# Windowed attention on TensorE: scores in 64-row tiles over plain keys, mixing in 64 x 64 tiles in two parts

## The edit

Keys are stored plainly in `k_t`, both heads of a pair in one copy by ScalarE, and VectorE's copies and their semaphores go. A score matmul has 64 rows (one head's features), 32 columns of weights and 64 columns of keys, and each side (even heads, odd heads) has its own PSUM bank; the mask is added by 8 matmuls of the same tiles instead of 2 wide ones. `scores` is one part now, waits for all query and key copies, and signals each side at its last matmul. The mixing reads the band in upper and lower 64 rows, only for the windows that those rows reach, in two parts: in `mix_near` the upper rows do pairs 0 to 3 and the lower rows pairs 4 to 7, in `mix` it is the other way round.

```diff
-        k_bd = sb("k_bd", [P, SEQS, PAIRS, SIDES, WINDOW + TOKENS])
+        k_t = sb("k_t", [P, SEQS, PAIRS, WINDOW + TOKENS])
...
-            def scores(u, half):
+            def scores(u):
...
-                pe.wait_ge(qk_ready[0][half], u + 1)
-                pe.wait_ge(qk_ready[1][half], u + 1)
-                pe.wait_ge(upper_keys_ready[half], u + 1)
+                for half in range(HALVES):
+                    pe.wait_ge(qk_ready[0][half], u + 1)
+                    pe.wait_ge(qk_ready[1][half], u + 1)
...
+                for w in range(TILE_WINDOWS):
+                    for side in range(SIDES):
+                        feats = slice(side * HEAD_DIM, (side + 1) * HEAD_DIM)
+                        mm(wide_ps[w * WINDOW:(w + 1) * WINDOW, side * CHUNK:(side + 1) * CHUNK],
+                           spread_b[feats, w * WINDOW:(w + 1) * WINDOW],
+                           mask_b[feats, 0 if tile == 0 else 1, :, :].rearrange("p h j -> p (h j)"),
+                           start=True, stop=False, skip_group_check=True)
+                for pair in range(PAIRS):
                     for w in range(TILE_WINDOWS):
                         at = tile * P + w * WINDOW
-                        last = mm(wide_ps[w * WINDOW:(w + 1) * WINDOW, pair * P:(pair + 1) * P],
-                                  q_t[:, u % 2, pair, w * WINDOW:(w + 1) * WINDOW],
-                                  k_bd[:, seq, pair, :, at:at + 2 * WINDOW],
-                                  start=False, stop=True, skip_group_check=True)
-                last.then_inc(scored[half], 1)
...
+                        for side in range(SIDES):
+                            feats = slice(side * HEAD_DIM, (side + 1) * HEAD_DIM)
+                            to = side * CHUNK + pair * 2 * WINDOW
+                            last = mm(wide_ps[w * WINDOW:(w + 1) * WINDOW, to:to + 2 * WINDOW],
+                                      q_t[feats, u % 2, pair, w * WINDOW:(w + 1) * WINDOW],
+                                      k_t[feats, seq, pair, at:at + 2 * WINDOW],
+                                      start=False, stop=True, skip_group_check=True)
+                            if pair == PAIRS - 1 and w == TILE_WINDOWS - 1:
+                                last.then_inc(scored[side], 1)
+
+            def mix_head(u, pair, side, rows):
...
+                own = v_sb[rows * HALF_ROWS:(rows + 1) * HALF_ROWS, SEQS - 1 - seq, tile, feats]
+                if rows == 0:
+                    windows = slice(0, TILE_WINDOWS - 1)
+                else:
+                    windows = slice(TILE_WINDOWS // 2, TILE_WINDOWS)
+                first = windows.start * WINDOW
+                last = mm(wide_ps[outs, pair * P + first:pair * P + windows.stop * WINDOW], own,
+                          band[rows * HALF_ROWS:(rows + 1) * HALF_ROWS, u % 2, windows, probs_of],
+                          start=pair == rows * CHUNK_PAIRS, stop=False, skip_group_check=True)
+                if rows == 1 and tile > 0:
+                    last = mm(wide_ps[outs, pair * P:pair * P + WINDOW],
+                              v_sb[HALF_ROWS:P, SEQS - 1 - seq, tile - 1, feats],
+                              band[HALF_ROWS:P, u % 2, TILE_WINDOWS, probs_of],
+                              start=False, stop=False, skip_group_check=True)
+                return last
+
+            def mix_phase(u, phase, done):
+
+                for i in range(CHUNK_PAIRS):
+                    lasts = [mix_head(u, (rows + phase) % 2 * CHUNK_PAIRS + i, side, rows)
+                             for side in range(SIDES) for rows in range(2)]
+                lasts[-2].then_inc(done, 1)
+                lasts[-1].then_inc(done, 1)
...
+            def mix(u):
+
+
+                pe.wait_ge(mixed_near, 2 * u + 2)
+                mix_phase(u, 1, mixed)
...
-                scores(step - 1, 0)
-                scores(step - 1, 1)
+                scores(step - 1)
                 ff_turn_back(step - 3)
                 ff_up(step - 3)
+                mix_near(step - 2)
+                turn_unit(step, 1, 1)
                 mix(step - 2)
-                turn_unit(step, 1, 1)
...
-                av(k_bd[0:HEAD_DIM, seq, pairs, 0, cols], turned_pairs[0:HEAD_DIM], ACT.Copy)\
-                    .then_inc(qk_ready[side][half], 1)
+                av(k_t[:, seq, pairs, cols], turned_pairs, ACT.Copy).then_inc(qk_ready[side][half], 1)
...
             def unit_step(step):
 
-                take_upper_keys(step - 1, 0)
                 turn_probs(step - 2)
...
                 ff_gate(step - 3)
-                take_upper_keys(step, 1)
                 ff_add(step - 3)
```

More of the change, by code:

```diff
@@ L242, in build @@
         v_projected, v_ready = sem("v_projected"), sem("v_ready")
-        upper_keys_ready, scored, maxed, lowered = (
-            [sem(f"{name}{half}") for half in range(HALVES)] for name in ("upper_keys_ready", "scored", "maxed", "lowered"))
+        scored, maxed, lowered = ([sem(f"{name}{side}") for side in range(SIDES)]
+                                  for name in ("scored", "maxed", "lowered"))
         exped, row_summed, inv_ready = sem("exped"), sem("row_summed"), sem("inv_ready")
@@ L247, in build @@
         band_ready = [sem(f"band_ready{i}") for i in range(2)]
-        mixed, att_ready, unified, attn_added = sem("mixed"), sem("att_ready"), sem("unified"), sem("attn_added")
+        mixed_near, mixed, att_ready, unified, attn_added = sem("mixed_near"), sem("mixed"), sem("att_ready"), sem("unified"), sem("attn_added")
         ff_shifted, ff_to_tokens = sem("ff_shifted"), sem("ff_to_tokens")
@@ L291, in loaded @@
             return 16 * (layer // 2 + 1)
-        ZEROED, MASK_STEPS, WARM_UPS = 9, 3, 21
+        ZEROED, MASK_STEPS, WARM_UPS = 6, 3, 21
         block = ctx.enter_context(nc.Block())
@@ L348, in spread_band @@
                 if u >= 2:
-                    sp.wait_ge(mixed, u - 1)
+                    sp.wait_ge(mixed, 2 * (u - 1))
                 else:
@@ L681, in turn_unit @@
                     pe.wait_ge(qk_ready[1][0], u + 1)
-                    pe.wait_ge(upper_keys_ready[0], u + 1)
                 elif side == 0:
@@ L688, in turn_unit @@
                     pe.wait_ge(qk_ready[1][1], u + 1)
-                    pe.wait_ge(upper_keys_ready[1], u + 1)
                 else:
@@ L698, in turn_unit @@
                 last.then_inc(turned[side][half], 1)
-            def scores(u, half):
+            def scores(u):
                 layer, tile, seq = place_of(u)
-                pe.wait_ge(qk_ready[0][half], u + 1)
-                pe.wait_ge(qk_ready[1][half], u + 1)
-                pe.wait_ge(upper_keys_ready[half], u + 1)
-                if u == 0 and half == 0:
+                for half in range(HALVES):
+                    pe.wait_ge(qk_ready[0][half], u + 1)
+                    pe.wait_ge(qk_ready[1][half], u + 1)
+                if u == 0:
@@ L709, in scores @@
                     pe.wait_ge(a_exped, 2 * A_ITEMS)
[L710 to L719, removed]
-                    pe.wait_ge(mask_ready, MASK_STEPS)
-                mm(wide_ps[:, half * CHUNK:(half + 1) * CHUNK], spread_b[0:2 * WINDOW, :],
-                   mask_b[0:2 * WINDOW, 0 if tile == 0 else 1, :, :].rearrange("p h j -> p (h j)"),
-                   start=True, stop=False, skip_group_check=True)
@@ L724, in scores @@
-                for pair in range(half * CHUNK_PAIRS, (half + 1) * CHUNK_PAIRS):
+                    pe.wait_ge(mask_ready, MASK_STEPS)
+                if u >= 2:
+                    pe.wait_ge(att_ready, u - 1)
+                elif u > 0:
+                    pe.wait_ge(lowered[0], u)
+                    pe.wait_ge(lowered[1], u)
+                for w in range(TILE_WINDOWS):
[5 more added lines that the diff above has]
+                           start=True, stop=False, skip_group_check=True)
@@ L733, in mix @@
-            def mix(u):
-                layer, tile, seq = place_of(u)
+                        for side in range(SIDES):
[7 more added lines that the diff above has]
+                                last.then_inc(scored[side], 1)
@@ new lines, in mix_head @@
+            def mix_head(u, pair, side, rows):
+                layer, tile, seq = place_of(u)
+                head = SIDES * pair + side
+                outs = slice(side * HEAD_DIM, (side + 1) * HEAD_DIM)
+                feats = slice(head * HEAD_DIM, (head + 1) * HEAD_DIM)
+                at = (side * PAIRS + pair) * WINDOW
+                probs_of = slice(at, at + WINDOW)
+                own = v_sb[rows * HALF_ROWS:(rows + 1) * HALF_ROWS, SEQS - 1 - seq, tile, feats]
[13 more added lines that the diff above has]
+                return last
@@ L738, in mix, with mix_near @@
+            def mix_phase(u, phase, done):
[4 more added lines that the diff above has]
+                lasts[-1].then_inc(done, 1)
+            def mix_near(u):
                 if u == 0:
@@ L751, in mix @@
```

(52 more changed lines are left out.)

## The program it belongs to

```python
def local_attention(q, k, v):                       # (b, heads, n, 64)
    bq, bk, bv = (t.reshape(b, h, n // 32, 32, d) for t in (q, k, v))
    bk2, bv2 = look(bk), look(bv)                   # the window before, and the own: 64 keys
    mask = (it < jb) | (it > jb + 32) | (jb == -1)
    sim = jnp.einsum('bhwie,bhwje->bhwij', bq, bk2) * 8.0
    attn = jax.nn.softmax(jnp.where(mask, -jnp.finfo(sim.dtype).max, sim), -1)
    return jnp.einsum('bhwij,bhwje->bhwie', attn, bv2).reshape(b, h, n, d)

x = attn_layer(shift_tokens(x), ...) + x            # l2 norm, rotary, local attention, @ Wo
x = ffn_layer(shift_tokens(x), ...) + x             # layer norm, @ W1, a * gelu(gate), @ W2
```

## The kernel as it stood

| quantity | value |
|---|---|
| time, median of 3 runs | 534.77 us (532.68 to 536.85) |
| span of the profiled execution, slowest core | 532.7 us |
| spans of the 8 cores | 529.3 to 532.7 us |
| mean granted TensorE clock, die 0 and die 1 | 0.994, 0.999 |
| TensorE matmuls busy | 481.9 us (90%) |
| VectorE busy | 432.7 us (81%) |
| GpSimd busy | 343.6 us (64%) |
| ScalarE busy | 334.1 us (63%) |
| upper-key copies on VectorE (L1839) | 48, 695 ns each |
| row maxima (L1849), 48 of them | first at 92.4 us, last at 497.8 us |

### Its profile

How to read it: one execution, slowest core, us unless ns; L and a number is a source line. 1 busy time by engine, 2 the same in 40 slices (tenths; PEclk the granted TensorE clock), 3 DMA queues, 4 the chain that set the end, 5 groups by cost and what they waited for, 6 DMA issues and landing times.

```text
span 532.7 us, 13191 instructions; the slowest of 8 cores (529.3 to 532.7 us)
## 1 busy us (share of the span) xinstructions
PE 481.9 (90%) x4865; PEld 339.4 (64%) x4865; DVE 432.7 (81%) x678; ACT 334.1 (63%) x574; POOL 343.6 (64%) x408
## 2 busy tenths in 40 slices
PE   7899987889999999999999999999999999989885
PEld 4555544457666666676666666766767667658674
DVE  4888698877997889889978888898788888986623
ACT  3356535366866776677667767776777577665543
POOL 9101367975776877777877668776788677757201
PEclk9999998999999999999999999999999999998999
DMA  8600220110143041141410611312404110110120
GB/s 207 198 2 1 50 80 2 32 45 11 26 105 100 11 113 37 41 131 35 113 45 3 165 39 36 87 36 48 149 11 123 36 25 17 36 41 2 36 50 10
DMA packets 25006, 31.08 MB, mean 58 GB/s; under 512 B 4720, under 2 KB 15728, under 8 KB 24944
## 3 DMA queue, kind: packets, MB, share of 16 engines
q1 hardware_dynamic: 24176, 29.53, 21.3%
q10 hardware_dynamic: 768, 0.72, 0.6%
HBM read 18.18 MB, written 0.26 MB: 35 GB/s over the span
## 4 chain that ended last, share of the span: by engine, by line
POOL 33%; issue 29%; DVE 12%; PE 5%; ACT 4%; SPq 1%; POOLq 0%; DVEq 0%; DMA 0%; ACTq 0%
POOL area L1448 15%; POOL area L1462 7%; DVE area L1825 5%; DVE area L1806 3%; POOL area L1456 2%; PE quad L648 2%; ACT ff_xn L1207 2%; POOL ff_rstd L1349 2%; DVE sumsq L1791 1%; POOL ff_var L1470 1%; POOL newton_b L1419 1%; POOL rnorm L1423 1%; POOL newton_a L1417 1%; POOL bounded L1404 1%; ACT guess L1126 1%
## 5 line engine op out<-in xcount | busy, mean ns | idle before, releaser
L1448 POOL TENSOR_TENSOR area<-area 128x1024 f32<-128x1024 f32 x48 | 113.6, 2366 | 42.5 <-DVE area L1825 40.8
L648 PE MATMUL quad<-w_qkv_sb,shifted 128*128 128x512 f32 x192 | 92.2, 604 | 2.7 <-DVE area L1825 1.5
L1456 POOL TENSOR_TENSOR area<-area,rnorm 128x1024 f32<-128x1024 f32 x48 | 91.5, 1908 | 3.3
L696 PEld LDWEIGHTS rest<-ident_f,area 128*128 128x128 f32 x384 | 43.9, 141 | 40.0 <-issue 27.0
L696 PE MATMUL rest<-ident_f,area 128*128 128x128 f32 x384 | 60.4, 280 | 7.0 <-ACT area L1140 2.3
L1462 POOL TENSOR_TENSOR area<-area,row_inv 128x1024 f32<-128x1024 f32 x24 | 45.7, 1902 | 30.2 <-DVE row_inv L1870 30.2
L1110 ACT ACTIVATE area<-quad 128x1024 f32<-128x1024 f32 x48 | 49.2, 1024 | 19.1 <-PE quad L648 18.6
L1791 DVE TENSOR_REDUCE sumsq<-area 128x16 f32<-128x1024 f32 x48 | 58.1, 1215 | 3.2 <-ACT area L1110 0.6
L1806 DVE TENSOR_TENSOR area<-quad,table 128x1024 f32<-128x1024 f32 x48 | 58.5, 1220 | 0.8 <-ACT area L1110 0.2
L758 PE MATMUL rest<-band,v_sb 128*64 128x128 f32 x768 | 57.6, 283 | 1.5 <-DMA band<-probs_t 1.5
L1825 DVE TENSOR_TENSOR area<-quad,table 128x1024 f32<-128x1024 f32 x48 | 58.3, 1215 | 0.1
(11 more groups left out here) (143 smaller groups left out, 902.1 us busy)
## 6 DMA issues: line engine op xcount, KB each, us to landing
band<-probs_t SPq DMA_DIRECT2D x170, 64.0 KB, 2.0
w_qkv_sb<-in_w_qkv SPq DMA_DIRECT2D x18, 512.0 KB, 7.9
w_o_sb<-in_w_o SPq DMA_DIRECT2D x6, 512.0 KB, 6.4
w_sb<-in_w SPq DMA_DIRECT2D x6, 341.0 KB, 6.7
w_sb<-in_w SPq DMA_DIRECT2D x6, 192.0 KB, 6.3
scales_sb<-in_scales SPq DMA_DIRECT2D x6, 128.0 KB, 5.3
band<-probs_t ACTq DMA_DIRECT2D x10, 64.0 KB, 2.2
area<-in_qk_pad SPq DMA_DIRECT2D x2, 256.0 KB, 4.6
```

The lines of the kernel that those rows point to most:

```text
L648: last = mm(unit_ps[side][:, i * CHUNK:(i + 1) * CHUNK], shifted[:, seq, tile * P:(tile + 1) * P], w_qkv_sb[:, layer % 2, at:at + CHUNK], ...
L696: last = mm(turn_ps[:, i * P:(i + 1) * P], rotated[:, u % 2, side, at:at + P], ident_f[:, :], start=True, stop=True, is_transpose=True)
L1448: tt(rotated[:, u % 2, side, :], rotated[:, u % 2, side, :], by_sin[:, side, :], ALU.add)\
L1456: tt(unit, unit, rnorm[:, side, :].unsqueeze(2).broadcast_to([P, HEADS, HEAD_DIM]), ALU.mult)\
```

## A guess before measuring

The prediction took a ring of waits through several engines as the bound. VectorE's added idling of 2.0 to 3.0 us less small gains, over some 20 exposed steps, gave about 36 us more: 571 us, range 547 to 592 us.

## On the chip

Slower: a run takes 12.4% more time than it did.

The kernel took 601.82 us (median of 4 runs, 598.42 to 614.54) against 534.15 us before: a ratio of 1.124 (95% interval 1.118 to 1.131), 67.7 us more. All eight cores lie between 586.0 and 602.2 us in the profiled execution, at a mean granted TensorE clock of 0.925 to 0.947; before it was 0.991 to 1.000.

The account below looks back on a forecast made before the run.

Parts of the forecast that it names:

- The ring of row sums, normalisation, projection, query copy, scores and maxima: Waits through several engines, closed by exponentials and feed-forward; claimed to set a step's length although TensorE is busy 90%.
- VectorE's key copies: 48 upper-key copies of 695 ns leave VectorE, mostly where it waits anyway; with shorter mixing, 0.1 to 0.3 us a step gained.
- The wait for the scores: All scores behind ScalarE's last query copy, 128 passes at 18 to 25 ns; VectorE idles 2.0 to 3.0 us more.
- The mixing: TensorE's mixing, claimed slightly shorter; a gain counted with the key copies as 0.1 to 0.3 us a step.
- The sum: Whole kernel: net 1.7 to 2.8 us a step, some 20 of 24 steps exposed; plus 34 to 56 us, say 36.

## Afterwards

### Why the prediction had the direction and missed the size

The main cause of the 67.7 us, in one line: the scores and the mixing were put later in a ring of waits that sets the length of a step, and the new tiles made TensorE idle more, which lowered its clock, and wait for its instructions inside dense bursts. Put together part by part, the time went from 534.4 us (kernel before) to 559.9 (new score tiles, first half still early, both sides signalled at the end), 578.0 (new mixing added) and 599.2 us (all scores behind the last query copy): 25.5, 18.2 and 21.2 us. The parts depend on the company they are in: the new mixing alone cost 14.9 us on the kernel before, and the late order with the old tiles 65.1 us.

- **The ring of row sums, normalisation, projection, query copy, scores and maxima was forecast to set the time, and it does.** With the old tiles, waiting for all query copies and signalling both halves at the end took the kernel from 533.8 to 598.9 us without one additional matmul. Idle matmuls put between the scores, behind the last copy, made VectorE wait some 1.2 us longer a step and added 0.94 us a step.
- **VectorE's key copies were forecast to give almost nothing (0.1 to 0.3 us a step with the mixing), and the trace agrees; no run takes them away alone.** VectorE's busy time fell by 33 us, and where the odd heads' keys were copied it now waits for the down projection, 64.2 us in all instead of 8.6 us.
- **The wait for the scores was over-sized.** The term was 2.0 to 3.0 us a step, from 18 to 25 ns for each of the 128 passes. They took 1.46 us, 11.4 ns each, and VectorE's wait was 1.13 us in a regular step, which over some 20 steps is 23 us and not 40 to 60. The nearest rows that I had were passes on 128 rows. Giving half of the scores back their early place was worth 21.2 us. This step alone would have made the forecast too high; that VectorE's waits there sum to 43.7 us comes from the steps with pauses, up to 4.3 us each, which were not forecast.
- **The mixing had the wrong sign, and this is the first step that failed.** It was forecast slightly shorter and so a gain. Its matmuls are shorter (2.3 against 2.9 us), but the change also put the key transposes between its two parts. On the kernel before, the new mixing alone cost 14.9 us, and TensorE waited there for GpSimd's scaling of the keys, 20.1 us in 19 steps. A part moved behind a wait of another engine inherits the wait. In the kernel after, this wait is only 4.2 us; how the 18.2 us of the mixing come about there is not shown.
- **TensorE's clock was left out, the second step that failed.** Before, the gaps around the scores were 0.3 to 0.6 us and the mean granted clock was 0.991 to 1.000; after, they are 1.36, 1.18 and 0.82 us, the granted clock falls to 0.50 for some 3 us in many steps (mean 0.925 to 0.947), and the up projection takes 2.55 instead of 1.59 us. Filling the gaps with idle matmuls brought the clock to 0.970 to 0.984 and the time from 599.2 to 590.9 us. These 8.3 us hold 5.4 us less of pauses and longer waits for GpSimd too, so the price of the clock by itself stays open. The Trainium skill, "TensorE: Matmul & The Clock Gate", section "What's actually happening", describes a clock gate of 1.2 and 2.4 GHz that follows the engine's activity; the 0.50 and 1.00 in this trace agree. That shorter scores should be bad for the clock is the trap: work that ends sooner leaves more idling if nothing behind it starts sooner.
- **The supply of instructions was left out, the third.** TensorE has 2,448 more matmul instructions, each with a weight load, and the queue q8 moved 59 instruction packets instead of 39 (16.4 KB each, 0.97 MB / 59), one more for every 245 more instructions of TensorE. Pauses without an awaited semaphore appeared within the score bursts, 14.3 us in 7, and on the eight cores each of the 66 pauses inside score and mixing passes ended 1.2 to 1.6 us after an instruction packet had landed. Cutting the old score matmuls in two, with nothing else changed, gave such pauses too, 35 on the eight cores with the same 1.2 to 1.6 us, and cost 12.3 us. So TensorE stood waiting for its instructions. More of them are not enough for that: the new mixing alone has 45 packets, with bursts of 48 passes in 1.16 us, 24 ns each, and no pause. The Trainium skill, "Runtime: NRT & Kernel Launch", section "Instruction fetch mechanics", says that each engine fetches its instructions itself in blocks of 16 KiB; the packets agree in size. It also says that the fetch is hidden behind the issue of instructions; here the pauses speak against it, and the measurement decides.
- **The sum.** The forecast was 34 to 56 us more, likeliest 36, with 592 us as the upper end. The over-sized wait was outweighed by three terms that were missing or of the wrong sign. That the upper end came within 10 us of the measured time is therefore in part luck: too much wait stood in for terms that were not there. What stays open is how the 25.5 us of the score tiles divide. In that kernel's profile the pauses are 4.5 us; from what the fillings did there, 3.6 us gained while the pauses grew by 8.0 us, I estimate some 12 us for the clock, if a pause costs its own length; the later start of the row maxima, 0.3 us a step, is part of the rest. Thinning the bursts also moved their end, so it could not settle their density.

### What to carry to other kernels

This kernel, with four units in flight, is set by a ring and not by its busiest engine. Where that is so, before merging two halves of a stage, look which of them runs while its neighbour is still being copied, since that overlap is what the merge gives up. Moving a part across another one also moves it behind that one's waits; read them in the trace, not only the durations. And count TensorE's instructions as a cost of their own: smaller tiles can finish sooner and still lose, through idle gaps that lower the clock and through instructions that arrive late. A pause in a dense burst that waits for no semaphore is worth holding against the times of the instruction packets.

### What the hardware showed that I had not expected

- 128 float32 passes of 64 rows, 32 columns and 64 streamed columns ran in 1.46 us, 11.4 ns for each, against 34 ns for passes of 128 rows, 32 columns and 128 streamed columns (1.08 us for 32). From start to start they are 9.7 and 26 ns apart on average, since a burst also holds the length of its last pass (0.23 and 0.28 us). The Trainium skill, "TensorE: Matmul & The Clock Gate", section "Wait — 56ns, not 53.3ns?", states a floor of about 25 ns from start to start however small the matmul; for tiles that take turns in different parts of the array this trace shows less than half of it.
- TensorE resumed 1.2 to 1.6 us after the landing of an instruction packet in each of the 66 pauses inside its score and mixing passes, on all eight cores. The kernel before, and the same kernel with its scores late, have 39 or 40 such packets and no such pause.
- Doubling the number of score instructions at unchanged work was free for the first 324 us on the profiled core and then cost 12 us by the end, so a look at the first steps would have called it harmless. Late is not the rule: in the kernel after the first pause comes at 102 us. What puts the first pause so late there is not shown.
- Idle matmuls that bring the clock back can bring pauses too: with the new score tiles alone the clock rose from about 0.96 to 0.98, the pauses from 4.5 to 12.5 us, and 3.6 us were gained.
